# Attention's output in seven batches of blocks, and first adjacency tiles loaded one stage earlier

**Profiler page.** One profiled execution on the slowest core, in us unless ns is written; L12 is line 12 of the kernel. 1 busy time (PEld: TensorE's weight loads), 2 busy tenths in 40 slices (PEclk: granted clock), 3 DMA queues, 4 the chain that ended last, 5 costly groups with the idle time before them and its releaser, 6 DMA issues. The chain is left out here.

```text
span 5946.4 us, 89216 instructions
## 1 busy us (share of the span) xinstructions
PE 4544.0 (76%) x25424; PEld 3198.5 (54%) x25425; DVE 3282.0 (55%) x4155; ACT 1711.3 (29%) x3422; POOL 1986.0 (33%) x1974
## 2 busy tenths in 40 slices
PE   6868665662899958888888888888601559998999
PEld 4646322221788835555555555545401358887888
DVE  6323987876100078989898988988693330000000
ACT  3423367895000030122333444444301120001000
POOL 0410055000000027777777777777602100000000
PEclk9989999886999989999999999999855579999999
DMA  8795567555566543445555656666514056767998
GB/s 183 170 176 118 125 240 287 242 251 221 210 267 273 225 129 100 128 136 150 158 168 172 180 180 189 196 187 196 181 63 127 5 218 270 291 266 233 302 299 263
DMA packets 750863, 1155.74 MB, mean 194 GB/s; under 512 B 315002, under 2 KB 676671, under 8 KB 731169
## 3 DMA queue, kind: packets, MB, share of 16 engines
q1 hardware_dynamic: 479043, 665.29, 33.3%
q10 hardware_dynamic: 208048, 339.88, 16.4%
q0 software_dynamic: 63664, 149.38, 9.8%
HBM read 771.64 MB, written 389.35 MB: 195 GB/s over the span
## 5 line engine op out<-in xcount | busy, mean ns | idle before, releaser
L1417 POOL DMA_INDIRECT at_qg<-q_d,at_slot x1616 | 1621.9, 1004 | 495.6 <-issue 487.4
L724 PE MATMUL bw_ps<-bw_mov,bw_sta 128*128 128x392 bf16 x7056 | 1582.4, 348 | 54.6 <-ACT bw_ps L677 24.6
L724 PEld LDWEIGHTS bw_ps<-bw_mov,bw_sta 128*128 128x128 bf16 x7056 | 630.7, 101 | 406.2 <-issue 133.4
L1457 PE MATMUL at_psk<-at_kp,at_hot 128*128 x4848 | 607.5, 233 | 296.2 <-DVE at_qg L1535 155.7
L1457 PEld LDWEIGHTS at_psk<-at_kp,at_hot 128*128 128x128 bf16 x4848 | 435.7, 101 | 628.6 <-issue 420.5
L724 PE MATMUL ba_ps<-ba_mov,ba_sta 128*128 128x392 bf16 x2352 | 513.4, 365 | 319.4 <-ACT ba_ps L684 126.6
L688 DVE TENSOR_TENSOR ba_mov<-iota,key 128x3136 bf16<-128x3136 f16 x294 | 526.4, 1790 | 132.8 <-PE ba_ps L724 128.1
L724 PEld LDWEIGHTS ba_ps<-ba_mov,ba_sta 128*128 128x128 bf16 x2352 | 241.8, 103 | 591.1 <-issue 474.6
L709 DVE TENSOR_TENSOR bw_sta<-bw_raw,kw 128x1024 bf16<-128x1024 bf16 x882 | 555.4, 685 | 0.0
L688 DVE TENSOR_TENSOR bw_mov<-bw_ps,lo 128x3136 bf16<-128x3136 f16 x294 | 523.7, 1781 | 41.1 <-PE bw_ps L724 40.7
L1021 PE MATMUL l3agg<-l3adjt,h 128*128 128x256 f32 (+1 forms) x2450 | 528.1, 377 | 20.4 <-ACT h L913 11.3
(11 more groups left out here) (330 smaller groups left out, 3958.3 us busy)
## 6 DMA issues: line engine op xcount, KB each, us to landing
adj_d<-ba_stage ACTq DMA_DIRECT2D x49, 3136.0 KB, 8.9
l0adjt<-adj_d SPq DMA_DIRECT2D x23, 6272.0 KB, 17.4
l2adjt<-adj_d SPq DMA_DIRECT2D x23, 6272.0 KB, 17.4
l3adjt<-adw_d SPq DMA_DIRECT2D x23, 6272.0 KB, 20.4
adw_d<-xall ACTq DMA_DIRECT2D x65, 1568.0 KB
adw_d<-bw_stage ACTq DMA_DIRECT2D x33, 1568.0 KB
at_rel<-rel_d SPq DMA_DIRECT2D x101, 512.0 KB
at_qg<-q_d,at_slot POOLq DMA_INDIRECT x1616
```

The source lines that it names most:

```text
L724: ins = pe.matmul(self.ps[:, bass.DynSlice(place, WCOL)], self.sta[:, k, u // 2, :, u % 2], self.mov[:, u // 2, :, u % 2], start=False, st ...
L1417: pool.indirect_dma_start(out=qg[:, ring, b, :], out_offset=None, in_=q_d[:, :], in_offset=bass.IndirectOffsetOnAxis(ap=slot[:, ring, b:b ...
L1457: ins = pe.matmul(ps_k[:, place_of(u):place_of(u) + KW], hot[:, par, half * HK + u, :], kp[:].rearrange("p j k n -> p (j k n)")[:, bass.Dy ...
```

**Starting point.**

| what | us |
|---|---|
| median of the timed runs | 5941.94 |
| the profiled execution: time, span of the core | 5948.19, 5946.4 |
| softmax's last store of sums issued and drained (PE clock 0.54) | 4513 to 4554 |
| places of the sums (DVE), then 49 gathers (POOL busy 46.32) | 4554 to 4623 |
| mask, reduction, ratio, v scaled: DVE busy 29.64 of 31.00, the others none | 4623 to 4654 |
| product with Wo, block by block: PE busy 76.76 of 81.00, DVE 16.36, ACT 14.37 | 4654 to 4735 |
| statistics, rows, gamma, beta, residual: DVE 33.35, ACT 19.28 of 55.00, never together | 4735 to 4790 |
| layer 2's first product | 4812.03 |
| layer 2 over, layer 3's first load issued, its first product | 5388, 5389.65, 5398.23 |

**Task.**

```python
weights = w / seg_sum[tgt]
attended = weights[..., None] * v[tgt]
agg = jax.ops.segment_sum(attended, tgt, num_segments=N).reshape(N, HIDDEN)
out = agg @ Wo + bo
x = nodes + out
mu = jnp.mean(x, axis=-1, keepdims=True)
var = jnp.var(x, axis=-1, keepdims=True)
return (x - mu) / jnp.sqrt(var + 1e-05) * gamma + beta
...
x = x + _L1_gnn_ref(h, ...)
h = jnp.maximum(_layernorm(x, axis=-1), 0.0)
x = x + _L2_gnn_ref(h, edge_index, ...)
h = jnp.maximum(_layernorm(x, axis=-1), 0.0)
x = x + _L3_gnn_ref(h, src, dst, edge_weight, ...)
```

**Modification.** The places of the sums are worked out on DVE ahead of the softmax instead of behind it, and name one group of eight sums (32 bytes) instead of a row of 128; the mask and the reduction over 16 go. The 49 gathers stay. Everything from the gather to h of layer 2 is done in seven batches of seven blocks, unrolled, with DVE in turn t scaling batch t, adding and taking statistics of batch t-1, and adding the residual of batch t-2. TensorE reads v itself (POOL's copy goes). v and h lie in the second tile buffer; both tile buffers now belong to layers 2 and 3 together. Layer 2's weights and first tile are loaded during `attention_output`; layer 3's first tile is loaded into the second buffer once layer 2's last but one product is done. The weights of layer 3 are loaded early too.

```diff
+    def variances(self, b):
...
+    def roots(self, b):
+        return self.nc.scalar.activation(self.rstd[:, b], self.mv[:, b, 1], ACT.Sqrt, bias=self.eps[:, 0:1], scale=1.0 / D)
+
+    def scales(self, b):
...
+CUTS = [0, 4, 12, 24, NB]
...
+def load_first(nc, c, tile, adj, by_source):
...
 def aggregate_layer(...):
...
-        load_first()
+        if not ready:
+            load_first(nc, c, tiles[:, 0, :], adj, epilogue.by_source)
+        pieces = 16 * c.layers
         load(1, 1, 0)
-        c.norm.factors()
-        c.norm.all_rows(h, c.x)
+        if rows is None:
+            c.norm.factors()
+            c.norm.all_rows(h, c.x)
...
         load(NG - 1, 0, NG // 2, last=True)
+        if then:
+            sp.wait_ge(s_agg, NG + 1)
+            then(tiles[:, 1, :])
...
     c.tables.close()
+    ends = places_of_ends(nc, c, alloc, c.after)
     segment_softmax(nc, c, alloc, scores_d, wsum_d)
-    attention_output(nc, c, a, alloc, row, v_d, h_d, wsum_d, x_d)
+    d = {"v": v_d, "h": h_d, "x": x_d, "wsum": wsum_d}
+    return lambda *more: attention_output(nc, c, a, alloc, row, d, ends, *more)
...
+def places_of_ends(nc, c, alloc, ctx):
...
+    chain(ve.tensor_tensor(ge[:], chf[:, :].unsqueeze(2).to_broadcast([P, NB, EB + 1]), first[:, :].unsqueeze(1).to_broadcast([P, NB, EB + 1]), ALU.is_ge))
+    chain(ve.tensor_reduce(last[:], ge[:], AX.X, ALU.add))
...
+    m = chain(ve.scalar_tensor_tensor(out=at[:], in0=chf[:], scalar=float(EB), in1=last[:], op0=ALU.mult, op1=ALU.add))
+    return at, some, none, m
-        h, v = sb("h3", [P, NB, D]), sb("v3", [P, NB, D])
...
-        for j in range(NB):
-            ld = c.Q.dma(pool.indirect_dma_start(out=wsum[:, j, :, :].rearrange("p b h -> p (b h)"), out_offset=None, in_=wsum_d[:, :], in_offset=bass.IndirectOffsetOnAxis(ap=at[:, j:j + 1], axis=0)))
-        wait(ve, ld, loads)
...
-        turned_ahead(pe, turn, products)
-        for e, f in ((pool, own_rows), (act, read_t), (ve, add)):
-            by_block(e, f)
-        ve.wait_ge(s_y, NB + 2)
-        nc.all_engine_barrier()
-        c.norm.begin("n4")
-        c.norm.all_stats(h)
-        c.norm.factors()
-        c.norm.all_rows(v, h, relu=False)
...
+def attention_output(nc, c, a, alloc, row, d, ends, h2, sage, linear, tiles):
...
+        v, h = (tiles[:, 1, k * NB * D:(k + 1) * NB * D].rearrange("p (j d) -> p j d", d=D) for k in range(2))
+        wo, bo, gamma, beta = sb("wo", [D, D]), sb("bo", [1, D]), sb("gamma", [P, D]), sb("beta", [P, D])
+        wsum, ratio = sb("wsum", [P, NB, HEADS]), sb("ratio", [P, 2, SEVEN, HEADS])
+        aT = sb("aT3", [P, 2, SEVEN * P])
+        ps_t = [psum(f"p3t{k}", [P, 1024]) for k in range(2)]
+        ps_p = [psum(f"p3p{k}", [P, 1024]) for k in range(2)]
...
+        def loads():
+            v_here.inc(sp.dma_start(v, d["v"].rearrange("(j p) d -> p j d", p=P)), 16)
+            v_here.inc(sp.dma_start(wo[:], a["L1_gnn_Wo"]), 16)
+            v_here.inc(sp.dma_start(bo[:], row(a["L1_gnn_bo"], D)), 16)
+            for t, n in ((sage.ws, "w_self"), (sage.wn, "w_neigh")):
+                L.dma(sp.dma_start(t[:], a["L2_gnn_" + n]))
+            for t, n in zip(sage.biases + linear.biases, ("L2_gnn_b_self", "L2_gnn_b_neigh", "L3_gnn_b")):
+                L.dma(sp.dma_start(t[:], row(a[n], D).to_broadcast([P, D])))
+            weights = L.dma(sp.dma_start(linear.w[:], a["L3_gnn_W"]))
+            h_here.inc(sp.dma_start(h, d["h"].rearrange("(j p) d -> p j d", p=P)), 16)
+            x_here.inc(sp.dma_start(c.x[:], d["x"].rearrange("(j p) d -> p j d", p=P)), 16)
+            x_here.inc(sp.dma_start(gamma[:], row(a["L1_gnn_gamma"], D).to_broadcast([P, D])), 16)
+            x_here.inc(sp.dma_start(beta[:], row(a["L1_gnn_beta"], D).to_broadcast([P, D])), 16)
+            load_first(nc, c, tiles[:, 0, :], c.adj_d, False)
+            return weights
+        weights = loads()
+        def sums():
+            wait(pool, placed)
+            for t in range(turns):
+                if t >= 2:
+                    pool.wait_ge(s_sums[t % 2], 16 * SEVEN * (t // 2))
+                for j in range(t * SEVEN, (t + 1) * SEVEN):
+                    pool.indirect_dma_start(out=wsum[:, j, :], out_offset=None, in_=d["wsum"].rearrange("e (b h) -> (e b) h", h=HEADS), in_offset=bass.IndirectOffsetOnAxis(ap=at[:, j:j + 1], axis=0)).then_inc(s_sums[t % 2], 16)
+        sums()
...
+        def tensor():
+            v_here.wait(pe, 48)
+            for t in range(turns):
+                ps = ps_t[t % 2]
+                q["scaled"].wait(pe, t + 1)
+                if t >= 2:
+                    q["copied"].wait(pe, t - 1)
+                for j in range(SEVEN):
+                    ins = pe.transpose(ps[:, j * P:(j + 1) * P], v[:, t * SEVEN + j, :], c.ident[:])
+                q["turned"].inc(ins)
+                q["copied"].wait(pe, t + 1)
+                if t == 0:
+                    wait(pe, copied)
+                if t >= 2:
+                    q["summed"].wait(pe, t - 1)
+                for j in range(SEVEN):
+                    o = ps_p[t % 2][:, j * P:(j + 1) * P]
+                    pe.matmul(o, aT[:, t % 2, j * P:(j + 1) * P], wo[:], start=True, stop=False)
+                    ins = pe.matmul(o, c.ones[0:1, :], bo[:], start=False, stop=True)
+                q["product"].inc(ins)
+        tensor()
+        def scalar():
+            for t in range(turns + 2):
+                if t < turns:
+                    q["turned"].wait(act, t + 1)
+                    if t >= 2:
+                        q["product"].wait(act, t - 1)
+                    act.copy(aT[:, t % 2, 0:512], ps_t[t % 2][:, 0:512])
+                    q["copied"].inc(act.copy(aT[:, t % 2, 512:SEVEN * P], ps_t[t % 2][:, 512:SEVEN * P]))
+                if 0 <= t - 1 < turns:
+                    q["summed"].wait(act, t)
+                    q["root"].inc(ny.roots(blocks(t - 1)))
+                if t >= 2:
+                    q["x_summed"].wait(act, t - 1)
+                    c.norm.roots(blocks(t - 2)).then_inc(s_xroot, 1)
+                if 0 <= t - 1 < turns:
+                    q["factor"].wait(act, t)
+                    for b in range((t - 1) * SEVEN, t * SEVEN):
+                        ins = act.activation(v[:, b, :], h[:, b, :], ACT.Identity, bias=ny.nbias[:, b:b + 1], scale=ny.rstd[:, b:b + 1])
+                    q["row"].inc(ins)
+                if t >= 2:
+                    act.wait_ge(s_xfactor, t - 1)
+                    for b in range((t - 2) * SEVEN, (t - 1) * SEVEN):
+                        c.norm.rows(h2, c.x, b)
+        scalar()
+        def vector():
+            def chain(*ins):
+                for x in ins:
+                    m = V(x)
+                wait(ve, m)
+            def scale(t):
+                b = blocks(t)
+                ws, r = wsum[:, b, :], ratio[:, t % 2, :, :]
+                def per_node(x):
+                    return x[:, b].unsqueeze(2).to_broadcast([P, SEVEN, HEADS])
+                ve.wait_ge(s_sums[t % 2], 16 * SEVEN * (t // 2 + 1))
+                chain(ve.tensor_tensor(ws, ws, per_node(some), ALU.mult))
+                chain(ve.tensor_tensor(r, ws, per_node(none), ALU.add))
+                chain(ve.reciprocal(r, r))
+                chain(ve.tensor_tensor(r, r, ws, ALU.mult))
+                x = v[:, b, :].rearrange("p j (h d) -> p (j h) d", d=HD)
+                if t == 0:
+                    v_here.wait(ve, 48)
+                q["scaled"].inc(ve.tensor_tensor(x, x, r.rearrange("p j h -> p (j h)").unsqueeze(2).to_broadcast([P, SEVEN * HEADS, HD]), ALU.mult))
+            def add(t):
+                b = blocks(t)
+                if t == 0:
+                    h_here.wait(ve, 16)
+                q["product"].wait(ve, t + 1)
+                y = h[:, b, :].rearrange("p j d -> p (j d)")
+                chain(*(ve.tensor_tensor(y[:, x], y[:, x], ps_p[t % 2][:, x], ALU.add) for x in (slice(0, 512), slice(512, SEVEN * P))))
+                chain(*(ve.bn_stats(ny.stats[:, k, :], h[:, k, :]) for k in range(b.start, b.stop)))
+                q["summed"].inc(ny.variances(b))
+            def add_x(t):
+                b = blocks(t)
+                if t == 0:
+                    x_here.wait(ve, 48)
+                z, x = v[:, b, :], c.x[:, b, :]
+                def per_row(w):
+                    return w[:, :].unsqueeze(1).to_broadcast([P, SEVEN, D])
+                V(ve.tensor_tensor(x, x, per_row(beta), ALU.add))
+                q["row"].wait(ve, t + 1)
+                chain(ve.tensor_tensor(z, z, per_row(gamma), ALU.mult))
+                chain(ve.tensor_tensor(x, x, z, ALU.add))
+                chain(*(ve.bn_stats(c.norm.stats[:, k, :], c.x[:, k, :]) for k in range(b.start, b.stop)))
+                q["x_summed"].inc(c.norm.variances(b))
+            for t in range(turns + 2):
+                if t < turns:
+                    scale(t)
+                if 0 <= t - 1 < turns:
+                    add(t - 1)
```

(158 more changed lines are left out.)

40 lines of the change are left out of this document (3 added, 37 removed).

**Predicted.** DVE and PE were taken to bind seven batches near 14.5 us a turn, about 120 us with fill and drain. Winning 124 us by layer 2's second tile and 13 at layer 3 gave 5805 us, 8 in 10 between 5783 and 5832.

**Outcome.** The edit saved 2.4% of the run time.

The changed kernel takes 5793.54 us, the median of four runs (5791.67 to 5801.27), against 5941.71 for the kernel before beside it: a ratio of 0.9755, 95% interval 0.9738 to 0.9772, 148 us less. The profiled execution took 5801.27 us, its span is 5799.5 us, 146.9 less than the span before.

What follows compares the result with a forecast made beforehand.

Steps and rivals of the forecast that it cites:

- DVE and TensorE bind the batches together: Attention's output, seven batches: DVE at 13.5 us and TensorE at about 13.5 us a batch limit the pace together.
- 14.5 us a turn: Attention's output: time from one batch to the next, DVE and TensorE at 13.5 each, about a microsecond waiting for ACT's roots.
- The first batch scaled near 4572: Start of attention's output: scaling can begin once v has landed, some 16 us after the barrier.
- 4693 in the forecast: End of attention's output: rows ready near 4693, after seven turns, fill and drain of about 120 us.
- Layer 2's second tile at 4718, 124 us won: Layer 2: second tile's products start near 4718 instead of 4842, its 22 us load about covered by the first tile's products.
- 13 us at layer 3, for the second tile's start: Layer 3: earlier first tile and no wait for weights start the second tile's products near 5418 instead of 5432.
- The places hide behind the softmax's loads: Ahead of the softmax: working out the places of the sums there adds no time.
- The other side: Attention's output to layer 3: serial hand-offs, early loads delaying v and gathers, layer 3 winning nothing: about 5950 us; slower 0.01.
- The forecast left it at half: Attention's output: TensorE's clock taken as 0.50, giving 77 us for 49 blocks, 11 a batch.

**Why the prediction was right.**

The main cause of the outcome: attention's output no longer runs as phases, in most of which one engine works and the others wait (beside TensorE's 77 us POOL, ACT and DVE had 45), but as seven batches that TensorE, DVE and ACT work on at the same time. TensorE, DVE, ACT and POOL are busy for 270 us together before and for 265 after in the stretch from the barrier ahead of it to layer 2's first product, while the stretch fell from 256.0 to 134.4 us. The runs told here that put a part back or left one out carry one register operation more for each loaded value, 62 us in the stages ahead, and are compared with the changed kernel that carries it too (5855.46 us). With the same batches, instructions and loads but each batch finished before the next began, the stretch took 86.6 us longer and the kernel 84.9 us longer, since each turn (from one batch to the next) then was 27.8 us instead of 12.94, with TensorE waiting 14.8 for DVE and DVE 13.1 for TensorE. So 87 of the 148 us are overlap across batches. Loading the first tiles of layers 2 and 3 ahead is worth 27 to 30 us: with each layer loading its own, the trace shows 26.7 more and the median 29.5. The rest is some 33 us. Of it the smaller gather without mask and reduction is worth 12.3 us where the batches run (with whole rows back the stretch was that much longer, though the whole kernel showed no clear loss). By the traces alone, the places of the sums worked out during a wait for the softmax's masks are worth 4.7 (5.3 us ahead of the first gather before, 0.6 after), and what lies between the last statistics and layer 2's first product, the load of layer 2's weights before, 5.4 (11.2 us before, 5.8 after); neither was put back alone. The wait for layer 3's weights that went is 6.2 more, also by the traces alone. The last few us are put down to nothing here. These parts were measured or read one at a time and needn't add up exactly.

Point by point:

- *DVE and TensorE bind the batches together.* Right. Relieving TensorE of 35 us (no bias products) shortened the stretch by 15.8 us and the turn from 12.94 to 12.06; relieving DVE of 15 us (no gamma and beta) shortened it by 3.1 and left the turn at 12.93. TensorE sets the turn and DVE stands 0.9 us behind it, so neither alone is worth much.
- *14.5 us a turn.* Too much: 12.94, with TensorE at the limit. DVE was put at 13.5 and has 12.0: operations of seven columns take 0.17 us, not the 0.2 of those on 49, and adding with statistics took 3.4 us, not 4.2. The microsecond of waiting for ACT's roots doesn't appear, since DVE adds the residual of the batch before in the meantime. TensorE was put at 13.5, 11 of work and 2.5 for ACT's copy between transposes and products, and has 12.94, 11.88 of work and 1.06 of waiting for that copy.
- *The first batch scaled near 4572.* Too early: 4576.5. Its first seven gathers and v were issued as reckoned, but DVE and TensorE turn layer 2's weights ahead of the first batch, and waited 17.9 us, until 4574.9, for the small loads behind v. Whether v alone had landed by 4572 isn't shown. This error and that of the turn have opposite signs, and by luck the two errors nearly cancel: the rows of h are ready at 4690, against 4693 in the forecast.
- *Layer 2's second tile at 4718, 124 us won.* Nearly: the first two tiles run without a gap and end 128 us earlier than before (4736.3 against 4864.7), or 129 counted from the barrier: 121.6 up to layer 2's first product and 7.7 in the two tiles. The second tile's load, asked for at 4690.4, didn't hold it up.
- *13 us at layer 3, for the second tile's start.* Mis-sized: 18.6 up to that tile's end, 6.2 until the first product, as the wait for the weights went (DVE stood idle 6.50 us there before, 0.31 after), and 12.4 until the third tile. There the first tile no longer waits 3.31 us for a piece of its load nor the second 5.72 for its own, and the granted clock over the two tiles' products is 0.94 and 1.00 where it was 0.88 and 0.93. The forecast's start of 5418 left the second tile about 3 us of waiting (an estimate: 5398.2 less 6.2 for the weights, and 22.6 for the first tile as it ran, make 5414.6); it had none, and its products took about 21 us where they had taken 23.06.
- *The places hide behind the softmax's loads.* Right: DVE still waits 6.1 us for the masks behind them.
- *The other side: hand-offs in series, 34 us a batch, and early loads that delay v and the gathers.* Neither happened. Even when the hand-offs were put in series a batch cost 27.8 us, and with and without the early loads of the first tiles the rows of h were ready 132.8 and 133.0 us after the first gather.

On the clock: the granted clock is 0.50, the 1.2 GHz level, through all of attention's output, before and after, although TensorE is busy for 47.6 of 51.9 us in the full turns, with one wait of 1.06 us in each; in the 46 us in which layer 2's first two tiles run it is 0.93. The forecast left it at half, and the turns bear that out. The Trainium skill, page "TensorE: Matmul & The Clock Gate", section "What's actually happening", says that the throttled state is the default and that activity releases it. The first half agrees with this trace; by the second, read plainly, the clock would have risen within the batches, and it didn't: the 0.50 of the row decides.

**What to carry to other kernels.**

Where a page shows several engines a third busy each and a timeline shows them one after the other, add up their busy time: if the sum is near the length of the stretch, there is overlap to win. Here batches with a lag of one or two between engines gave 87 us, the mask, the reduction and the longer rows that went 12. Size such a pipeline by the slowest engine's busy time per batch, what it waits for inside its own batch (1.06 us a turn here, for the copy between its transposes and its products; to transpose the next batch ahead of the products was not tried), and a fill and a drain, and expect that relieving that engine alone brings only the distance to the second (0.9 us a turn here, of the 5 that were taken away). A buffer that is only reused two stages later is a place to load into: the first tile of the next stage, asked for one tile before the stage ends, took away waits that came back as soon as it was loaded at the stage's start (26.7 us for two layers).

**What the runs showed of the hardware.**

Gathers of 128 rows cost POOL the same for 32 bytes a row as for 512: 0.94 us each, 0.30 between them; they landed a median of 6.6 us after issue with 32 bytes and 6.3 with 512. The Trainium skill, page "DMA: Bandwidth & Descriptors", section "Specifications", gives 512 bytes as the least transfer for full rate. Here nothing was lost below that size: the pace of issuing, 1.24 us a gather, was the same in both.

One register operation for each of the 2352 values that TensorE loads in the first building stage, together with those on ScalarE, made that stage 52 us longer (874.3 against 822.3 us from its first product to its last), 22 ns a value. In the second building stage, which loads as many values but multiplies three times for each, the same operations cost 16.6 us (2084.7 against 2068.1), 7 ns a value. So register work of a sequencer can be on the path, though it counts as no busy time, and what it costs depends on the stage: 22 ns is no fixed price.
